# Expert stage of a two-block metaformer: token-weight spreads in 32x32 tiles, spreads and expert products by half units

## The diff under test

The spread of one bank, a matmul of 32 rows by 128 columns of weights, becomes four matmuls of 32x32. The expert products of a unit are issued in two halves, by images (`c`) and no longer by banks (`r`), and each half waits only for the half of `weigh_x` that it reads. The halves of the spreads and of the products alternate. VectorE's counts of `ex_mm` go by half units.

```diff
             def weigh_x(k, u):
                 ...
                 if k >= 3:
-                    dve.wait_ge(ex_mm, k - 2)
+                    dve.wait_ge(ex_mm, 2 * (k - 3) + u + 1)
             def sum_y(a, v):
-                dve.wait_ge(ex_mm, EX * (a + 1))
+                dve.wait_ge(ex_mm, 2 * EX * (a + 1))
             def spread_w(k, u):
                 a, e = UNITS[k]
                 if k >= 1:
                     pe.wait_ge(weighed_x, 2 * (k - 1) + u + 1)
-                for g in (2 * u, 2 * u + 1):
-                    rows = slice(C * g, C * (g + 1))
-                    last = nc.tensor.matmul(PS[:, g, 0:HALF], epar("esel")[rows, e * 128:(e + 1) * 128],
-                                            WT[rows, a * HALF:(a + 1) * HALF], start=True, stop=True)
+                for j in range(J):
+                    for g in (2 * u, 2 * u + 1):
+                        rows = slice(C * g, C * (g + 1))
+                        last = nc.tensor.matmul(PS[C * j:C * (j + 1), g, 0:HALF],
+                                                epar("esel")[rows, e * 128 + C * j:e * 128 + C * (j + 1)],
+                                                WT[rows, a * HALF:(a + 1) * HALF], start=True, stop=True)
                 last.then_inc(w_spread, 1)

-            def experts(k):
+            def experts(k, u):
                 a, e = UNITS[k]
-                pe.wait_ge(weighed_x, 2 * k + 2)
-                if k == EX:
+                pe.wait_ge(weighed_x, 2 * k + u + 1)
+                if k == EX and u == 0:
                     pe.wait_ge(summed_y, 2)
-                xw = XW[k % 3]
-                last = strips(lambda r: 4 + r, lambda r: epar("ew")[:, e * C:(e + 1) * C],
-                              lambda rows, c: xw[rows, c * HALF:(c + 1) * HALF], e == 0, e == EX - 1)
+                for c in (2 * u, 2 * u + 1):
+                    for r in range(GROUPS):
+                        rows = slice(C * r, C * (r + 1))
+                        last = nc.tensor.matmul(PS[C * c:C * (c + 1), 4 + r, 0:HALF], epar("ew")[rows, e * C:(e + 1) * C],
+                                                XW[k % 3][rows, c * HALF:(c + 1) * HALF], start=e == 0, stop=e == EX - 1)
                 last.then_inc(ex_mm, 1)
...
             for k in range(len(UNITS)):
-                if k + 1 < len(UNITS):
-                    for u in range(2):
+                for u in range(2):
+                    if k + 1 < len(UNITS):
                         spread_w(k + 1, u)
-                experts(k)
+                    experts(k, u)
                 if k % EX == 4:
                     biases(k // EX)
```

## The computation

```python
def _L1_ffn_ref(x, router_w, router_b, expert_w, expert_b):
    B, N, D, C, E, K = (8, 2048, 32, 32, 8, 2)
    router_probs = jax.nn.softmax(x @ router_w + router_b, axis=-1)
    top_p, top_i = jax.lax.top_k(router_probs, K)
    top_p = top_p / jnp.sum(top_p, axis=-1, keepdims=True)
    expert_out = jnp.einsum('bnd,edc->bnec', x, expert_w) + expert_b
    gathered = jnp.take_along_axis(expert_out, top_i[..., None], axis=2)
    return jnp.einsum('bnk,bnkc->bnc', top_p, gathered)
# ...
t = _to_tokens(x)                                   # x: (16, 24, 24, 32) float32
t = t + _L1_ffn_ref(_ln_t(t), router_w, router_b, expert_w, expert_b)
```

## Where the time went without the edit

| | before |
|---|---|
| time, median of 3 | 771.96 us |
| the profiled execution's own time | 776.96 us |
| its span | 775.2 us |
| granted TensorE clock, whole span | 0.948 |
| PE busy / DVE busy, whole span | 637.2 us (82%) / 625.9 us (81%) |
| first spread starts / last expert product starts | 723.74 us / 766.74 us |
| in 715 to 776 us: spreads on PE (L1383) | 21.8 us, 128 records |
| in 715 to 776 us: expert products on PE (L391) | 16.4 us, 512 records |
| in 715 to 776 us: `weigh_x` on DVE (L1054) | 22.6 us, 32 instructions; idle before 15.8 us, released by L1383 |
| chain of waits, 715 to 776 us | PE L1383 31.9%, PE L391 20.8%, PE L1400 9.0%, DVE L1054 5.8% |

### One profiled run, no edit

How to read it: one execution, slowest core, us unless ns; L and a number is a source line. 1 busy time by engine, 2 the same in 40 slices (tenths; PEclk the granted TensorE clock), 3 DMA queues, 4 the chain that set the end, 5 groups by cost and what they waited for, 6 DMA issues and landing times. The chain is left out here.

```text
span 775.2 us, 14062 instructions
## 1 busy us (share of the span) xinstructions
PE 637.2 (82%) x5592; PEld 399.8 (52%) x5598; DVE 625.9 (81%) x683; ACT 365.4 (47%) x583; POOL 470.1 (61%) x239
## 2 busy tenths in 40 slices
PE   7899779978749888888888888888888887796695
PEld 4787436645415545545545545545545544452242
DVE  4376974233169999999999999999999999978765
ACT  3222246653676556556556556556556554312000
POOL 2000000001129999999999999999999999960000
PEclk9999989987977999999999999999999999998677
DMA  8500000000079878987778888977977877800001
GB/s 352 250 3 3 1 2 1 1 2 2 9 186 219 213 200 202 221 205 203 225 201 204 223 201 200 227 200 202 225 201 204 222 204 191 224 3 1 1 18 47
DMA packets 35490, 110.44 MB, mean 142 GB/s; under 512 B 6816, under 2 KB 8992, under 8 KB 35040
## 3 DMA queue, kind: packets, MB, share of 16 engines
q1 hardware_dynamic: 35200, 108.71, 53.0%
q0 software_dynamic: 224, 0.83, 0.3%
HBM read 105.97 MB, written 3.54 MB: 141 GB/s over the span
## 5 line engine op out<-in xcount | busy, mean ns | idle before, releaser
L591 POOL TENSOR_TENSOR ring<-ring,big 128x1152 f32<-128x1152 f32 x74 | 193.8, 2632 | 7.9 <-DVE ring L964 7.9
L196 PE MATMUL banks<-ring,main_params 128*128 128x288 f32 x592 | 173.8, 422 | 0.6 <-POOL ring L591 0.6
L734 ACT ACTIVATE big<-big,small 128x576 f32<-128x576 f32 x192 | 142.5, 765 | 28.9 <-DVE ring L964 15.8
L952 DVE TENSOR_TENSOR banks<-banks,big 128x576 f32<-128x576 f32 x192 | 141.0, 741 | 8.3 <-PE banks L1303 8.3
L964 DVE TENSOR_TENSOR_SCAN ring<-big,banks 128x576 f32<-128x576 f32 x111 | 146.0, 1337 | 1.5
L1302 PE MATMUL banks<-big,selectors 96*128 96x512 bf16 x192 | 73.4, 393 | 63.3 <-DVE ring L964 32.9
L196 PEld LDWEIGHTS banks<-ring,main_params 128*128 128x128 f32 x592 | 105.2, 191 | 36.1 <-issue 4.0
L567 POOL COPY big<-normed 128x288 f32<-128x288 f32 x8 | 3.0, 430 | 175.1 <-DVE normed L493 175.1
L591 POOL TENSOR_TENSOR normed<-normed,big 128x1152 f32<-128x1152 f32 x36 | 94.5, 2632 | 0.6 <-DVE normed L964 0.5
L734 ACT ACTIVATE banks<-big,small 128x576 f32<-128x576 f32 x64 | 47.5, 742 | 77.4 <-DVE ring L964 44.4
L196 PE MATMUL banks<-normed,main_params 128*128 128x288 f32 x288 | 83.5, 420 | 0.0
(11 more groups left out here) (192 smaller groups left out, 1005.6 us busy)
## 6 DMA issues: line engine op xcount, KB each, us to landing
big<-bc_rows SPq DMA_DIRECT2D x256, 288.0 KB, 4.4
big<-bc_rows SPq DMA_DIRECT2D x128, 144.0 KB, 4.5
big<-toeplitz_in SPq DMA_DIRECT2D x1, 3584.0 KB, 25.0
big<-toeplitz_in SPq DMA_DIRECT2D x1, 2560.0 KB, 15.6
bc_rows<-big SPq DMA_DIRECT2D x16, 144.0 KB, 3.6
big<-toeplitz_in SPq DMA_DIRECT2D x1, 1536.0 KB, 10.3
residual<-x_in SPq DMA_DIRECT2D x2, 576.0 KB, 5.8
out<-big SPq DMA_DIRECT2D x16, 72.0 KB, 1.8
```

Source lines behind the costliest of these rows:

```text
L196: last = nc.tensor.matmul(PS[rows, 2 * p + a, 0:HALF], lhsT, rhs[:, bass.ds(at + a * HALF, HALF)], start=start, stop=stop, skip_group_chec ...
L591: nc.gpsimd.tensor_tensor(slots, slots, CT[k % 5], ALU.mult).then_inc(weighted, 1)
L734: nc.scalar.activation(out, DT[b % 3], ACT.Exp, scale=ANEG[:, s:s + 1]).then_inc(decay_set, 1)
L952: nc.vector.tensor_tensor(u, u, DTX[n // DS % 2], ALU.mult).then_inc(u_dve, 1)
```

## Timing with the edit

Run time stayed within half a per cent, down by 0.45%.

| | before | after |
|---|---|---|
| time, median of 20 runs each | 773.18 us (771.12 to 777.24) | 770.01 us (766.42 to 775.49) |
| ratio after / before, 95% interval | | 0.9955 [0.9939, 0.997] |
| profiled execution: own time / span | 776.96 / 775.2 us | 769.57 / 767.8 us |
| first spread starts / last expert product ends | 723.74 / 767.52 us | 720.65 / 760.29 us |
| first `weigh_x` to the residual behind the last product, on DVE | 725.10 to 767.69: 42.6 us | 721.96 to 760.31: 38.4 us |

The kernel is faster by 0.45%, some 3.5 us. The two profiled executions lie 7.4 us apart, more than the medians, because that of before was one of its slower ones, at a mean clock of 0.948 where its runs have 0.956 in the median.

What follows compares the result with a forecast made beforehand. TensorE was taken to bound the stage: +4.5 us at half clock and up to +1 us at full, less 0.2 us for the shorter last half and perhaps 2 us of overlap, forecast as +3.5 us: 775.5 us, range 765.0 to 780.0 us.

Steps and rivals of the forecast that it cites:

- the other side: Expert stage: tiles queue independently, a unit streams 2.2 us at half clock, VectorE bounds full clock; 765 us; chance of faster 0.36.
- the sum of 7 us: Expert stage, if tiles queue independently: saving of 9 x 0.6 + 7 x 0.3, some 7 us.
- the 0.3 us a unit: Units at full clock, if tiles queue independently: saving per unit, counted for seven units, with VectorE the bound at 1.5 us.
- a unit has three streaming times in a row instead of two: Spreads and products in issue order: 3 x (0.98 + 0.13) = 3.3 us against 2.8 us at half clock.
- the weight loads of the layer norm: Layer norm's second pass: last weights loaded 1.11 us after the first of 2.09 us began; one set beyond that in use.
- a half that meets a busy tile holds back all free ones behind it: Half spreads and half products share four tiles; with issue in order, a busy tile delays the free ones behind it.
- the 0.98 us of a whole streaming time: Sixteen expert products at half clock: streaming part of their 1.26 us, the other 0.28 us being loading and issue.
- The terms of the forecast: Expert stage: +4.5 us at half clock, up to +1 us at full, less 0.2 us (shorter last half) and perhaps 2 us (overlap).
- The smaller tiles save no array time by themselves: Spreads: they already use all sixteen tiles, as four wide ones; smaller tiles only remove the switch of shape.
- The count of nine units at half clock: Expert stage: nine units taken at half clock and seven at full, giving +4.5 us and up to +1 us.

## Afterwards

### Why the prediction was wrong

The forecast was 775.5 us, slower than before; the measured time was 770.0 us, faster by 0.45%. It lay inside the range of 765 to 780 us, but on the other side.

**Main cause of the outcome.** The shape of the spreads brought the gain: with the spreads in 32x32 tiles and the old order and waits, the kernel took 0.9953 of the time before, and with the full change 0.9955; issuing by half units alone, with wide spreads, gave 1.0355. Spreads and expert products now have one shape, and TensorE works on both at once, where before each group began only as the other ended.

The time itself was saved where the clock had been at half. In the profiled executions the expert stage ran at half clock for 5.5 us after the change and for some 25 us before, and all of its 4.2 us of gain lies in the stretches in which the kernel before ran at half clock: 18.70 us became 14.95 us for the first six of the sixteen units, and 11.06 us became 9.91 us for the eleventh to the fourteenth. In the stretches where both ran at full clock, 8.79 us became 9.42 us (the seventh to the tenth unit) and 4.04 us became 4.07 us (the last two), though a unit in which VectorE only multiplies fell from 1.62 and 2.04 us by turns to 1.63 us. Two things are in that gain and were not separated: a unit at half clock got shorter (2.36 us from the second to the third unit with only the spreads changed, 3.12 us before), and fewer units ran at half clock. That the time at half clock goes down with 32x32 spreads is shown by every profile; why it does is open.

**What the prediction had right.** All sixteen tiles work side by side, the spread used them all before, and what smaller tiles remove is the drain at each change of shape. It also named the other side in time: 765 us if tiles run independently, with a unit of 2.2 us at half clock and VectorE close to the limit at full clock. The direction and the overlap came out so, but not the sum of 7 us: the 0.3 us a unit that it gave back at full clock showed in the time of the stage as 0.25 us over three units in one stretch and as nothing in two others, and the clock, which it left as it was, changed.

**The step that failed** is "a unit has three streaming times in a row instead of two", 3.3 us at half clock and 1.8 to 2.1 us at full. It rested on the weight loads of the layer norm, which show that a tile holds two weight sets, and went on from there to say that a half that meets a busy tile holds back all free ones behind it. The first does not entail the second. In the layer norm every tile has the same load in the same order, so it could not show what happens where loads differ. In the changed kernel, free tiles got their products 0.08 us after the spread began, ahead of the spread's own second pass at 0.48 us. Holding back exists, but in part: a half spread whose data was ready at 723.38 us began at 723.81 us, behind the last loads of the products. The first two steps of the stage, from one unit's first multiplication to the next, were 2.13 and 2.67 us (the last 0.6 us of the second at full clock), where the kernel before had 2.19 and 3.12 us, and a unit at full clock in which VectorE only multiplies was 1.63 us. These stand in place of the 3.3 and the 1.8 to 2.1 us. With the spreads in tiles and the old order the second step was 2.36 us, so the holding back by unequal halves may be the 0.3 us between the two, not the 0.98 us of a whole streaming time. The terms of the forecast also add up to +3.3 us at most, not +3.5 us, too little to matter here.

**"The smaller tiles save no array time by themselves"** was read as if they saved nothing without the half units. The drain they remove was seen and then not priced. With wide spreads in the order by half units, a unit cost 2.66 us at full clock instead of 1.63 us; that holds the drains and also the half of the array that stays unused while half a group runs, since half a spread took 1.33 us at half clock and a whole one 1.34 us.

**The count of nine units at half clock** was taken over from the kernel before as if it were given. The changed kernel had about three, all at the start. In the three profiled kernels with 32x32 spreads (the changed one, the one with only the spreads changed, and the changed one with idle matmuls ahead of the stage) the clock stood at full from 727 us at the latest to the last product. In the three with wide spreads (the kernel before, the same with idle matmuls ahead, and the one with half units alone) it was down for 14 to 28 us of the stage. In the median over the runs the mean clock of the whole execution was 0.956 before and 0.965 after.

**Is it the clock alone?** Sixteen idle matmuls put ahead of the stage let it begin at full clock. With them the kernel before took 773.34 us, nothing measurable against the same kernel without them (0.9985, interval 0.9962 to 1.0008), and the changed one 768.12 us, so the change was still worth 4 to 5 us. But in the kernel before the clock fell again within the stage, so the two were never at equal clock throughout. Of the single executions, the one of the kernel before that had the highest mean clock, 0.970, took 767.79 us, and four of the changed one at 0.970 took 766.43 to 768.19 us. So at equal clock no more than a microsecond or two of the gain is shown to be left, and no run held the clock equal through the stage. Why the clock comes back sooner and stays was not isolated: in the changed kernel TensorE idled for 1.34 us at 741.9 us and the clock stayed up, so idle time alone doesn't explain it. The Trainium skill, TensorE: Matmul & The Clock Gate (Part 1), says that a monitor sets the clock by how busy the engine has been of late; no run here varied that by itself.

**The half units** brought nothing: 0.9955 with them, 0.9953 without. At full clock such a unit took 1.63 us with either order, and VectorE fills 1.42 to 1.44 us of that. At the change from the first half to the second they cost time in the profiled executions: four units took 9.42 us with them and 8.43 us without, as the second half of a spread stands behind products that wait for the residual.

### What to carry to other kernels

Where two kinds of small matmuls alternate on TensorE, try one tile shape for both first: here the two kinds never overlapped with two shapes and did with one, and finer interleaving with two shapes cost 3.6% of the whole kernel. Before a shorter step between units is called the gain, compare the same stretch of work at the same clock: here the step at full clock fell by 0.2 us on average, and of three stretches at full clock one was 0.25 us shorter, one the same and one 0.6 us longer. Before a forecast adds up streaming times of groups with unequal tiles, look for a place in the trace where tiles are loaded unequally; one where all are loaded alike says how deep a tile is filled, not who waits for whom. And do not carry a count of half-clock units from one kernel to the next; give the sum for both clocks.

### What was not expected of the hardware

- Float32 matmuls on free tiles started 0.40 us ahead of earlier ones in program order, which waited for their own tiles (four product records at 722.85 us, eight spread records at 723.25 us).
- In the kernel before with idle matmuls ahead, the granted clock fell within the stage although it had begun at full: 1.00 from 720 to 730 us, then a mean of 0.68 and 0.64 in the next two stretches of 5 us (half clock from about 732 to 739 us), with PE busy 4.33 and 5.00 us of 5 us. In the changed kernel with the same idle matmuls it stayed at 1.00 from 720 to 755 us, with PE busy 3.80 to 5.00 us of 5 us. Before the fall PE was busy 5.00 us of 5 us, from 725 to 730 us. The busy time of PE in the profile did not tell the two kernels apart.
- With wide spreads in half units, TensorE was busy 5.00 us of every 5 us from 730 us on and still stood at half clock until about 752 us.
- Half a spread of 32x128 (four records) took 1.33 us at half clock and 0.76 us at full, and a whole one (eight records) 1.34 and 0.77 us.
